# Item rows of the last tile but one, fetched one by one by SyncE and ScalarE from byte addresses in registers

## The diff under test

The rows fetched one by one are now the 128 item rows of tile 14, the last but one, and no longer half of those of tile 15. SyncE fetches rows 32 to 127, ScalarE rows 0 to 31: five after its first cast, three before the first small features, and four in each of six groups. VectorE multiplies the row numbers by the 148 bytes of a row, and the DMAs address the table as bytes and carry 137 bytes instead of 148. Registers are loaded 32 at a time. GpSimd has 31 gathers, all of 128 rows. In TensorE's tail the transposition of tile 14 stands ahead of the last layer of the group before and a bias.

```diff
+REC_BYTES = 137
-LAST_TILE = TILES - 1
-
-ROW_LOADS = [2 * n for n in SIZES]
-LOADED = 16
-
-HALF = P // 2
+ROWS_TILE = TILES - 2
+ROWS_GROUP = GROUPS - 2
+
+ROW_LOADS = [2 * n - (g == ROWS_GROUP) for g, n in enumerate(SIZES)]
+
+LOADED = 32
+
+ACT_ROWS = 32
...
+        item_bytes = item_rec.rearrange("r c -> (r c)").bitcast(mybir.dt.uint8)
+
+        def row_places(engine, p):
+            _, at = nc.values_load_multi_w_load_instructions(
+                byte_at[0:1, p:p + LOADED], engines=[engine], min_val=0, max_val=(RECS - 1) * 4 * REC_RUN,
+                skip_runtime_bounds_check_because="VectorE clamps the numbers")
+            return at
+
+        def row_room(p):
+            return Z[p:p + 1, ROWS_TILE, COL_ITEM:COL_ITEM + REC_RUN].bitcast(mybir.dt.uint8)[:, 0:REC_BYTES]
+
+        def item_row(at):
+            return item_bytes[bass.ds(at, REC_BYTES)].rearrange("(a n) -> a n", a=1)
+
         @block.sync
...
-            sp.wait_ge(last_ready, 1)
-            for p in range(HALF, P, LOADED):
-                _, rows = nc.values_load_multi_w_load_instructions(
-                    lastx[0:1, p:p + LOADED], engines=[mybir.EngineType.SP], min_val=0, max_val=RECS - 1,
-                    skip_runtime_bounds_check_because="VectorE clamps the numbers")
-                for i, row in enumerate(rows):
-                    sp.dma_start(Z[p + i:p + i + 1, LAST_TILE, COL_ITEM:COL_ITEM + REC_RUN],
-                                 item_rec[bass.ds(row, 1), :]).then_inc(last_rows_in, 16)
+            sp.wait_ge(bytes_ready, 1)
+            for p in range(ACT_ROWS, P, LOADED):
+                for i, at in enumerate(row_places(mybir.EngineType.SP, p)):
+                    sp.dma_start(row_room(p + i), item_row(at)).then_inc(sp_rows_in, 16)
...
                     for f, table, at, run in ((0, user_rec, 0, REC), (1, item_rec, COL_ITEM, REC_RUN)):
-                        n = HALF if t == LAST_TILE and f == 1 else P
+                        if t == ROWS_TILE and f == 1:
+                            continue
...
+            act.wait_ge(bytes_ready, 1)
+            places = row_places(mybir.EngineType.Activation, 0)
+
+            def fetch_rows(first, n):
+                for p in range(first, first + n):
+                    act.dma_start(row_room(p), item_row(places[p])).then_inc(act_rows_in, 16)
+
             act.wait_ge(tab_summed, 2)
             nc.scalar.copy(part[0][:, :], tab[:, :]).then_inc(part_ready, 1)
+            fetch_rows(0, 5)
             act.wait_ge(rest_ready, 1)
...
+            fetch_rows(5, 3)
             small_features(0)
...
                     h1_relu(g, 1)
+                fetch_rows(8 + 4 * g, 4)
                 if g == 0:
                     one_hot(15)
                 h2_relu(g)
...
-                nc.vector.tensor_scalar(lastx[:, :], psTurned, float(RECS - 1), None, ALU.min).then_inc(last_ready, 1)
+                nc.vector.tensor_scalar(byte_at[:, :], psTurned, float(RECS - 1), 4.0 * REC_RUN, ALU.min, ALU.mult)\
+                  .then_inc(bytes_ready, 1)
...
-                if g == GROUPS - 1:
-                    pe.wait_ge(last_rows_in, HALF * 16)
+                if g == ROWS_GROUP:
+                    pe.wait_ge(sp_rows_in, (P - ACT_ROWS) * 16)
+                    pe.wait_ge(act_rows_in, ACT_ROWS * 16)
...
             layer1(a)
+            transposes(b)
             layer4(a - 1)
             lone_bias(1)
-            transposes(b)
             layer2(a)
```

More of the change, by code:

```diff
@@ L170, in rec_kernel @@
         ridx = sb("ridx", [P, 2, TILES], i32)
-        lastx = sb("lastx", [1, P], i32)
+        byte_at = sb("lastx", [1, P], i32)
         pq = sb("pq", [P, NFEAT, TILES])
@@ L283, in rec_kernel @@
         dve_done = sem("dve_done")
-        last_turned = sem("last_turned")
+        row_turned = sem("row_turned")
         idx_ready = sem("idx_ready")
-        last_ready = sem("last_ready")
-        last_rows_in = sem("last_rows_in")
+        bytes_ready = sem("bytes_ready")
+        sp_rows_in = sem("sp_rows_in")
+        act_rows_in = sem("act_rows_in")
         s16_ready = sem("s16_ready")
@@ L360, in _ @@
                         pool.indirect_dma_start(
-                            out=Z[0:n, t, at:at + run], out_offset=None, in_=table,
-                            in_offset=bass.IndirectOffsetOnAxis(ap=ridx[0:n, f, t:t + 1], axis=0),
+                            out=Z[:, t, at:at + run], out_offset=None, in_=table,
+                            in_offset=bass.IndirectOffsetOnAxis(ap=ridx[:, f, t:t + 1], axis=0),
                         ).then_inc(rows_in[g], 16)
@@ L483, in _, with byte_numbers @@
             nc.vector.tensor_scalar(ridx[:, :, :], rq2[:, :, :], float(RECS - 1), None, ALU.min).then_inc(idx_ready, 1)
-            def last_numbers():
-                dve.wait_ge(last_turned, 1)
-                nc.vector.tensor_scalar(lastx[:, :], psTurned, float(RECS - 1), None, ALU.min).then_inc(last_ready, 1)
+            def byte_numbers():
+                dve.wait_ge(row_turned, 1)
+                nc.vector.tensor_scalar(byte_at[:, :], psTurned, float(RECS - 1), 4.0 * REC_RUN, ALU.min, ALU.mult)\
+                  .then_inc(bytes_ready, 1)
             def price_terms():
@@ L650, in machine_sums @@
                     dve.wait_ge(rows_in[g], ROW_LOADS[g] * 16)
-                    if g == GROUPS - 1:
-                        dve.wait_ge(last_rows_in, HALF * 16)
+                    if g == ROWS_GROUP:
+                        dve.wait_ge(sp_rows_in, (P - ACT_ROWS) * 16)
+                        dve.wait_ge(act_rows_in, ACT_ROWS * 16)
                 pair = Z[:, ts, 0:Z_COLS].rearrange("p t (f c) -> p t f c", f=2)[:, :, :, 0:MACH]
@@ L681, in machine @@
                 return machine_fm(groups, m)
-            last_numbers()
+            byte_numbers()
             slot_numbers()
@@ L927, in _ @@
             pe.wait_ge(dve_done, RAISED)
-            nc.tensor.transpose(psTurned, rq2[:, 1, LAST_TILE:TILES], ident[:, :]).then_inc(last_turned, 1)
+            nc.tensor.transpose(psTurned, rq2[:, 1, ROWS_TILE:ROWS_TILE + 1], ident[:, :]).then_inc(row_turned, 1)
             keep_busy(psX, EARLY)
```

## What the kernel has to compute

```python
feat = one_hot_of_all_ids_and_price            # 2048 x 19945
logit_dense = feat @ w_dense + b_dense
logit_fm = 0.5 * sum(square(feat @ fm_v) - square(feat) @ square(fm_v), axis=1)
deep_in = concatenate([t[i] for t, i in zip(tables, ids)] + [price], axis=1)
h = relu(deep_in @ W1 + b1)                    # 256
h = relu(h @ W2 + b2)                          # 128
h = relu(h @ W3 + b3)                          # 64
y = logit_dense + logit_fm + (h @ Wo + bo)[:, 0]
```

## Baseline

| | |
|---|---|
| median of three | 53.3 us (53.29 to 53.45) |
| the profiled execution, its time and its span | 53.5 us, 51.7 us |
| TensorE matmul busy | 45.3 us (88%) |
| VectorE busy | 35.0 us (68%) |
| ScalarE busy | 23.8 us (46%) |
| GpSimd busy | 31.8 us (61%) |
| gathers by GpSimd | 32, median 945 ns |
| rows fetched by SyncE | 64 |
| granted TensorE clock | full in all slices |

### One profiled run, no edit

The page is one execution under the profiler, slowest core; times in us unless marked ns, Lnnn a source line. Parts: engine busy times, 40 slices in busy tenths (PEclk is TensorE's granted clock), DMA queues, the critical chain, the costliest instruction groups (busy, mean ns, idle before and its releaser), DMA issues.

```text
span 51.7 us, 1418 instructions
## 1 busy us (share of the span) xinstructions
PE 45.3 (88%) x426; PEld 32.9 (64%) x431; DVE 35.0 (68%) x126; ACT 23.8 (46%) x68; POOL 31.8 (61%) x39
## 2 busy tenths in 40 slices
PE   0999779989989999999999999999899689979800
PEld 0323107685959677797798797793788358949600
DVE  2037998998475199999059989859507976679430
ACT  0383307790659707733634635533460653376400
POOL 5117788777777777777777777777777777000000
PEclk9999999999999999999999999999999999999999
DMA  0589522322222231223222212321323112100000
GB/s 0 57 267 373 119 15 12 16 13 16 23 19 13 22 13 15 20 15 13 28 13 15 13 15 13 24 17 13 28 15 16 12 16 20 12 0 0 0 0 6
DMA packets 2311, 1.70 MB, mean 33 GB/s; under 512 B 1152, under 2 KB 2048, under 8 KB 2304
## 3 DMA queue, kind: packets, MB, share of 16 engines
q0 software_dynamic: 1024, 0.57, 19.4%
q10 hardware_dynamic: 432, 0.55, 4.0%
q1 hardware_dynamic: 848, 0.50, 3.2%
HBM read 1.61 MB, written 0.01 MB: 31 GB/s over the span
## 4 chain that ended last, share of the span: by engine, by line
POOL 47%; issue 17%; PE 13%; DMA 10%; POOLq 4%; DVE 2%; ACT 1%
POOL Z L360 47%; DMA Z<-item_rec,ridx 6%; PE psH L868 4%; DMA rid_sb<-row_ids 4%; POOLq L139 3%; PE psX L856 2%; PE psH L881 1%; PE psH L883 1%; POOLq L366 1%; PE psF L916 1%; ACT XT L400 1%; ACT h L409 1%; PE psH L894 1%; PE psF L912 1%; PE psF L881 1%
## 5 line engine op out<-in xcount | busy, mean ns | idle before, releaser
L360 POOL DMA_INDIRECT Z<-user_rec,ridx x16 | 15.6, 978 | 6.7 <-issue 4.6
L360 POOL DMA_INDIRECT Z<-item_rec,ridx x16 | 15.3, 956 | 4.9 <-issue 4.9
L868 PE MATMUL psH<-XT,w_sb 101*128 101x256 f32 (+1 forms) x36 | 9.1, 375 | 0.3 <-ACT XT L400 0.2
L922 PE MATMUL psX<-still 128*128 128x512 bf16 x19 | 6.6, 483 | 1.7 <-DVE still L479 1.2
L409 ACT ACTIVATE h<-psH,facts_sb 128x256 f32<-128x256 f32 (+1 forms) x8 | 3.7, 460 | 8.3 <-PE psH L883 8.3
L637 DVE TENSOR_SCALAR h<-psH,facts_sb 128x256 f32<-128x256 f32 (+1 forms) x8 | 3.6, 448 | 5.4 <-PE psH L868 5.2
L868 PEld LDWEIGHTS psH<-XT,w_sb 101*128 101x128 f32 x36 | 5.9, 189 | 2.1 <-issue 1.7
L835 PE MATMUL psF<-part,hot 125*128 125x100 bf16 x96 | 7.0, 207 | 0.0
L835 PEld LDWEIGHTS psF<-part,hot 125*128 125x128 bf16 x96 | 5.6, 101 | 0.9
L404 ACT ACTIVATE h<-psH,facts_sb 128x256 f32<-128x256 f32 (+1 forms) x10 | 4.5, 452 | 2.4 <-PE psH L868 2.4
L840 PE MATMUL psF<-part,hot 124*128 124x53 bf16 x96 | 5.2, 188 | 0.0
(11 more groups left out here) (108 smaller groups left out, 71.3 us busy)
## 6 DMA issues: line engine op xcount, KB each, us to landing
Z<-item_rec SPq DMA_DIRECT2D x64, 0.1 KB
w_sb<-weights ACTq DMA_DIRECT2D x1, 352.0 KB, 4.3
emap<-spread SPq DMA_DIRECT2D x1, 256.0 KB, 4.4
Z<-user_rec,ridx POOLq DMA_INDIRECT x16, 3.2
Z<-item_rec,ridx POOLq DMA_INDIRECT x16, 2.9
tab<-tables ACTq DMA_DIRECT2D x1, 153.0 KB, 2.9
slot_sb<-slots SPq DMA_DIRECT2D x1, 128.5 KB, 3.0
ids<-ints SPq DMA_DIRECT2D x1, 72.0 KB, 4.1
```

The costliest lines, as they stand in the source:

```text
L360: pool.indirect_dma_start(out=Z[0:n, t, at:at + run], out_offset=None, in_=table, in_offset=bass.IndirectOffsetOnAxis(ap=ridx[0:n, f, t:t ...
L868: nc.tensor.matmul(psH1[c][:, 0:SIZES[g] * P], w1s[:, c * P:(c + 1) * P], XT[:, tokens(g)], start=True, stop=True).then_inc(h1_done, 1)
L922: nc.tensor.matmul(bank[:, :], still[:, 0:P], still[:, :], start=True, stop=True)
```

## Timing with the edit

The kernel now needs 1.0% more time.

The change made the kernel slower: 53.66 us median against 53.16, a ratio of 1.010 with a 95% interval of 1.007 to 1.014. All ratios leave out executions more than 1.5% above the fastest of their kernel, in the change two of eleven (57.1 and 57.5 us, at a mean granted clock of 0.896). The profiled execution took 53.66 us, with a span of 51.7 us. The one profiled before the change had the same span: at 53.5 us it was longer than any of the eleven measured beside the change (52.74 to 53.45), so the loss doesn't show as a difference between the two spans.

What follows compares the result with a forecast made beforehand. TensorE is busy nearly all the time up to 43 us, but GpSimd's 32 gathers release the last groups. Removing TensorE's wait before tile 15 gave 53.3 - 0.2 = 53.1 us, range 52.8 to 55.5.

Steps and rivals of the forecast that it cites:

- The earlier transposition of tile 14 only changes the order of work that TensorE does anyway.: TensorE's tail from 43.4 us on: moving tile 14's transposition up was taken to add no time.
- Tile 14 must be there at about 43.4 us.: TensorE's tail: the time by which the item rows of tile 14, fetched one by one, had to have landed.
- The pace of the rows: SyncE's issue: 0.30 to 0.35 us a row and 0.08 for its load, 96 rows ending at 40 to 45 us.
- The gain of 0.2 us: TensorE before tile 15's transposition: its 0.19 us wait can go, as that tile's item gather moves from 43.13 to 41.88.
- ScalarE's share: Four issues a group fit its 1.48 us wait; loads and five issues delay early casts about a microsecond, absorbed by TensorE's slack.
- The way to the other side: SyncE's rows late: at about 0.5 us a row about 62 us, at 0.42 about 54.5; chance of slower 0.34.

## Afterwards

### Why the prediction was wrong

The prediction forecast 53.1 us, 0.2 us faster; the kernel took 53.66 us, 0.5 us slower. The main cause: SyncE's last item row of tile 14 lands at 43.12 us, while TensorE gets to that tile's transposition at about 42.7; the transposition had been moved ahead of 0.48 us of ready work, so TensorE, which works in order, stands for 0.76 us and does that work afterwards. With only the transposition moved back the ratio to the kernel before fell from 1.010 to 0.999; with only SyncE's rows cut from 96 to 64 it fell to 0.995, and from 96 to 92 to 0.998. Either half of the cause taken away, the order or the late rows, removes the loss.

- **"The earlier transposition of tile 14 only changes the order of work that TensorE does anyway."** This is the step that failed. With 96 rows on SyncE the new order puts a wait of 0.76 us ahead of the last layer of the group before (0.12 us) and a bias (0.36 us). In the old order the same rows, just as late, bring no loss against the kernel before (0.999), since those two pieces fill the wait: tile 14 begins at 43.51 us against 43.47, but the second layer of tiles 12 and 13 behind it at 43.84 against 44.27. Nor is the work itself the same: where TensorE does not wait, the four pieces whose order was changed take 1.43 us in the new order (SyncE cut to 92 rows) and 1.20 us in the old (64 rows), mostly because the first part of the second layer takes 0.63 us instead of 0.43. The times (0.998 and 0.995 of the kernel before in the new order, with 92 and 64 rows, and 0.993 in the old with 64) lean the same way, but their intervals overlap. The Trainium skill, page "DMA: Bandwidth & Descriptors", section "Rules for kernel authors", says to issue a DMA early and to wait on its semaphore late; the run with the transposition moved back agrees: it gained 0.6 us, of which the trace shows 0.43 as the earlier start of the second layer.
- **"Tile 14 must be there at about 43.4 us."** This deadline was too late by 0.7 us, the second failed step. It was read off one execution of the kernel before, whose gather of tile 13 started at 38.14 us. In the change it started at 37.45, and in the six profiles of its variants between 37.4 and 37.9; TensorE had nothing left but tile 14 at 42.71. SyncE's rows do not follow the gathers: without ScalarE's rows that gather started at 37.92 and TensorE stood 0.44 us before tile 14, in the change 0.76. Of the 0.69 us between 38.14 and 37.45, the first gather brings 0.27 (3.64 against 3.37 us); the rest is slow gathers (six of 1.00 to 1.12 us against two of 1.10 and 1.14, the others 0.94). Why they were slow was not tried.
- **The pace of the rows** was right: 0.30 to 0.35 us a row and 0.08 for its load were forecast. In the change a row takes 0.32 us, and 32 loads take about 2.1 us, 0.065 each. The end was put between 40 and 45 us; the last issue was at 41.92. What the sum left out, without a reason, is the way from the last issue to TensorE: 1.20 us to the landing and 0.35 more until the transposition began.
- **The gain of 0.2 us** was right in its mechanism: the idle time before tile 15 (0.19 us) is gone in the change. But the new order takes 0.23 us more in the pieces ahead of it, so the change as built had little or nothing to gain even with its rows early: with 92 of them on SyncE the ratio was 0.998 (0.993 to 1.003), and with 64 it was 0.995 (0.991 to 0.999), but 53.08 us against 53.09 taken over all executions at a clock near full. The clearest gain is that of 64 rows with the old order, 0.993 (0.988 to 0.998), a kernel that leaves out 32 of the rows.
- **ScalarE's share** was right: its first cast came 1.0 us later (6.86 against 5.86 us), but the first transposition was no later (15.08 against 15.13), and without ScalarE's rows the ratio stayed at 1.012.
- **The way to the other side** that the prediction named, SyncE's rows coming in late, is the one that happened, at its small end. At 0.42 us a row it had 54.5 us, though by its own terms 96 rows from 4 us on end at 44.3, 0.9 us behind its deadline, which gives 54.0; at 0.39 us a row, with the load, the wait was already there.

### What to carry to other kernels

When an engine that works in order is made to wait earlier, price the move by when the data land, and against the earliest time at which the engine may get there in any execution, not the one that a single profile shows. Where a transfer ends as close to its use as here (0.4 us after TensorE was ready for it), the wait for it belongs behind all work that is ready without it. And a stream of row fetches that runs through the whole kernel is a second critical path: here four rows of 96, each 0.32 us, made the difference between the loss (1.010) and none (0.998).

### What the runs showed of the hardware

With four rows more on SyncE, 100 DMAs instead of 96, the loss grew by 2.9 us, where four times 0.32 us had been expected. In that run TensorE stood for 1.5 us before tile 14, and after that its granted clock went to 0.52 of full from 46.5 to 50 us, near the lower of its two levels (1.2 GHz); the part behind the wait took 1.2 us longer than in the change. The wait of 0.76 us in the profile of the change was not followed by this: the clock stayed at full. All four executions with 100 DMAs had a mean clock below 0.96, which speaks for the wait as the cause, but it is not shown: in the profiled execution with SyncE cut to 64 rows the clock was 0.53 from 43.5 to 47.0 us, though between 8 us and then TensorE had stood for 0.32 us at most. What the runs show is the price of such a stretch of 3.5 us: 1.2 us in the first of these two, and 1.0 in the second, where the tail from the end of the first layer of tiles 12 and 13 to the last reduction took 7.15 us (43.01 to 50.16) against 6.14 at full clock with 92 rows.

The 128 rows fetched one by one are short of issue time and not of DMA bandwidth: from 6.2 to 42.0 us, while SyncE issued its rows back to back (0.23 us of issuing in each 0.32), the DMA engines were busy for 28% of the time, and with ScalarE's 32 rows left out SyncE's 96 took 35.83 us instead of 35.92. The Trainium skill, page "DMA: Bandwidth & Descriptors", section "Rules for kernel authors", says that spreading DMAs over several issuing engines saves issue time only; here that was what the 32 rows on ScalarE were for, and issuing them in its idle time cost nothing that could be measured (a ratio of 1.010 with them, 1.012 without).
